# Product of turned probabilities and folded values in three passes over rounded and low parts

## The edit

VW and PT get two parts each: a rounded part of type fp32r, which ACT writes as it wrote the fp32 value before, and a low part, PSUM minus the rounded part, which DVE writes. The product of one chunk becomes three fp32r matmuls in place of one fp32 matmul. DVE makes the four low parts of batch 0's VW ahead of the norm, those of later batches in the tile of their fold, and the low part of PT after it has finished the tile before. PT's low part has one buffer. A bank of MM that held a fold of the values, and TP, are free for TensorE once DVE has written the low part.

```diff
-            st.VW = ar(f"{name}_VW", [P, 2, CHUNKS, D], F32)
+            st.VW = [ar(f"{name}_VW{x}", [P, 2, CHUNKS, D], F32R) for x in "hl"]
...
-            st.PT = ar(f"{name}_PT", [P, 2, CHUNKS, P], F32)
+            st.PT = [ar(f"{name}_PTh", [P, 2, CHUNKS, P], F32R), ar(f"{name}_PTl", [P, 1, CHUNKS, P], F32R)]
...
+            if kind == "v":
+                return st.sig.at("vw_low", n + 1)
             return st.sig.at("mm_read0", act)
...
             def turn(n):
                 if n:
-                    pe.wait_ge(*sg.at("tp_read", n))
+                    pe.wait_ge(*sg.at("pt_low", n))
...
             def project(n):
-                pe.wait_ge(*sg.at("tp_read", n + 1))
+                pe.wait_ge(*sg.at("pt_low", n + 1))
...
                 for j in range(CHUNKS):
-                    mm = pe.matmul(out[:, 0:D], st.PT[:, n % 2, j, :], st.VW[:, b % 2, j, :], start=(j == 0), stop=(j == CHUNKS - 1))
+                    for k, (p, v) in enumerate(((0, 0), (0, 1), (1, 0))):
+                        mm = pe.matmul(out[:, 0:D], st.PT[p][:, 0 if p else n % 2, j, :], st.VW[v][:, b % 2, j, :],
+                                       start=(j == 0 and k == 0), stop=(j == CHUNKS - 1 and k == 2))
...
+            def fold_low(n):
+                b, j, u = n // 4, 2 * (n % 4), st.uses.index(("v", n))
+                dve.wait_ge(*sg.at("mm_read0", sum(k in ("kv", "v", "a") for k, _ in st.uses[:u + 1])))
+                dve.tensor_tensor(st.VW[1][:, b % 2, j:j + 2, :], MM[:, u % 2, :].rearrange("p (j d) -> p j d", j=2),
+                                  st.VW[0][:, b % 2, j:j + 2, :].bitcast(F32), ALU.subtract).then_inc(sg("vw_low"), 1)
+
+            for k in range(4):
+                fold_low(k)
             norm_vector(dve, st.norm)
...
+            def turned_low(n):
+                dve.wait_ge(*sg.at("tp_read", n + 1))
+                if n:
+                    dve.wait_ge(*sg.at("mm_full0", st.uses.index(("out", n - 1)) + 1))
+                dve.tensor_tensor(st.PT[1][:, 0, :, :].rearrange("p j q -> p (j q)"), TP.rearrange("p a q -> p (a q)"),
+                                  st.PT[0][:, n % 2, :, :].rearrange("p j q -> p (j q)").bitcast(F32), ALU.subtract).then_inc(sg("pt_low"), 1)
...
             for n in range(T):
                 weigh(n)
                 if n + 1 < T:
                     lower(n + 1)
...
+                for kind, k in st.plan[n]:
+                    if kind == "v":
+                        fold_low(k)
                 if n:
                     finish(n - 1)
+                turned_low(n)
             finish(T - 1)
```

More of the change, by code:

```diff
@@ L1174, in cross_buffers @@
                 wkv_loaded=16, wq_loaded=16, wo_loaded=16, bo_loaded=16, kbd_done=B, vbd_ready=B, mm_full0=len(kinds),
-                mm_read0=st.act_reads, sc_full0=T, sc_read0=T, tp_full=T, tp_read=T,
+                mm_read0=st.act_reads, pt_low=T, vw_low=4 * B, sc_full0=T, sc_read0=T, tp_full=T, tp_read=T,
                 p_ready=T, exp_done=T, soft_steps=3 * T, x_done=T, bias_added=B, bias_ready=1,
@@ L1291, in project @@
                 assert st.uses[at[0]] == ("out", n)
-                pe.wait_ge(*sg.at("tp_read", n + 1))
+                pe.wait_ge(*sg.at("pt_low", n + 1))
                 b = n // BT
                 if n % BT == 0:
-                    u = st.uses.index(("v", 4 * b + 3))
-                    pe.wait_ge(*sg.at("mm_read0", sum(k in ("kv", "v", "a") for k, _ in st.uses[:u + 1])))
+                    pe.wait_ge(*sg.at("vw_low", 4 * b + 4))
                 for j in range(CHUNKS):
-                    mm = pe.matmul(out[:, 0:D], st.PT[:, n % 2, j, :], st.VW[:, b % 2, j, :], start=(j == 0), stop=(j == CHUNKS - 1))
+                    for k, (p, v) in enumerate(((0, 0), (0, 1), (1, 0))):
+                        mm = pe.matmul(out[:, 0:D], st.PT[p][:, 0 if p else n % 2, j, :], st.VW[v][:, b % 2, j, :],
+                                       start=(j == 0 and k == 0), stop=(j == CHUNKS - 1 and k == 2))
                 end(mm)
@@ L1341, in read @@
                     j = 2 * (n % 4)
-                    ins = act.activation(st.VW[:, b % 2, j:j + 2, :], bank.rearrange("p (j d) -> p j d", j=2), ACT.Copy)
+                    ins = act.activation(st.VW[0][:, b % 2, j:j + 2, :], bank.rearrange("p (j d) -> p j d", j=2), ACT.Copy)
                 ins.then_inc(sg("mm_read0"), 1)
@@ L1365, in fill @@
                     act.wait_ge(*sg.at("mm_full0", st.uses.index(("out", n - 2)) + 1))
-                act.activation(st.PT[:, n % 2, :, :].rearrange("p j q -> p (j q)"), TP.rearrange("p a q -> p (a q)"), ACT.Copy)\
+                act.activation(st.PT[0][:, n % 2, :, :].rearrange("p j q -> p (j q)"), TP.rearrange("p a q -> p (a q)"), ACT.Copy)\
                     .then_inc(sg("tp_read"), 1)
```

## What the kernel has to compute

```python
def _L0_xattn_ref(x, context, ln_gamma, ln_beta, w_q, w_kv, w_out, b_out, gate):
    xn = _layernorm(x, ln_gamma, ln_beta)
    q = (xn @ w_q).reshape(B, SQ, NUM_HEADS, DIM_HEAD)
    k, v = jnp.split(context @ w_kv, 2, axis=-1)      # then split into heads
    scores = jnp.einsum('bqhd,bkhd->bhqk', q * SCALE, k)
    attn = jax.nn.softmax(scores, axis=-1)
    out = jnp.einsum('bhqk,bkhd->bqhd', attn, v).reshape(B, SQ, INNER)
    out = out @ w_out + b_out
    return out * jnp.tanh(gate[0])
x = x + _L0_xattn_ref(_layernorm(x, axis=-1), ctx_1024, ...)
```

## The kernel as it stood

| | |
|---|---|
| median of 3 runs | 2772.63 us (2771.72 to 2772.96) |
| profiled execution, its own time | 2771.39 us |
| profiled execution, span | 2769.6 us |
| PE busy in the span | 2305.3 us (83%) |
| DVE busy | 1381.4 us (50%) |
| ACT busy | 1241.9 us (45%) |
| chain that ended last, PE's share | 78% |
| of that, the product at L1298 | 4% |
| L0x, L1298 from first to last start | 73.7 to 208.1 us |
| L2x, L1298 from first to last start | 1037.8 to 1179.3 us |

### One profiled run, no edit

How to read it: one execution, slowest core, us unless ns; L and a number is a source line. 1 busy time by engine, 2 the same in 40 slices (tenths; PEclk the granted TensorE clock), 3 DMA queues, 4 the chain that set the end, 5 groups by cost and what they waited for, 6 DMA issues and landing times.

```text
span 2769.6 us, 35429 instructions
## 1 busy us (share of the span) xinstructions
PE 2305.3 (83%) x13930; PEld 1859.4 (67%) x13930; DVE 1381.4 (50%) x2229; ACT 1241.9 (45%) x1858; POOL 515.3 (19%) x353
## 2 busy tenths in 40 slices
PE   6994999959333489989999999999796699957995
PEld 4774999837122257678999999898574344337885
DVE  3655666465654445543333333333454454446665
ACT  3432777624144343334444544444442254424663
POOL 1002788500011200000000000000001200007882
PEclk9996999979655689989999999999898698968998
DMA  3004566500200000000000000100000000025564
GB/s 108 1 1 137 205 225 223 171 29 1 95 0 0 0 1 1 0 31 31 16 16 31 31 16 17 55 1 1 1 1 10 1 2 2 4 69 175 200 208 146
DMA packets 52071, 156.58 MB, mean 57 GB/s; under 512 B 13506, under 2 KB 30671, under 8 KB 40016
## 3 DMA queue, kind: packets, MB, share of 16 engines
q0 software_dynamic: 22080, 104.98, 11.2%
q1 hardware_dynamic: 29840, 49.48, 5.3%
HBM read 139.45 MB, written 18.38 MB: 57 GB/s over the span
## 4 chain that ended last, share of the span: by engine, by line
PE 78%; DVE 11%; issue 4%; POOL 3%; ACT 2%; DMA 2%; SPq 1%; DVEq 0%; POOLq 0%; ACTq 0%
PE PS L458 13%; PE PS L436 13%; PE PS L811 10%; PE PS L828 7%; PE PS L1298 4%; PE PS L1273 4%; PE PS L2255 2%; PE PS L1590 2%; PE PS L1610 2%; PE PS L2268 1%; POOL b_qb L1839 1%; PE PS L1285 1%; PE PS L1247 1%; PE PS L2234 1%; PE PS L1578 1%
## 5 line engine op out<-in xcount | busy, mean ns | idle before, releaser
L584 DVE TENSOR_TENSOR L2f_hl<-L2f_h,L2f_hh 128x512 fp32r<-128x512 f32 x256 | 176.8, 691 | 463.5 <-ACT L2f_hh L510 463.5
L507 ACT ACTIVATE L2f_h<-PS,cols 128x512 f32<-128x512 f32 x256 | 175.9, 687 | 373.4 <-PE PS L436 373.4
L458 PE MATMUL PS<-L2f_w2h,L2f_hl 128*128 128x256 f32 x1024 | 290.2, 283 | 0.0
L458 PE MATMUL PS<-L2f_w2l,L2f_hh 128*128 128x256 f32 x1024 | 290.0, 283 | 0.0
L458 PE MATMUL PS<-L2f_w2h,L2f_hh 128*128 128x256 f32 x1024 | 288.5, 282 | 0.0
L436 PE MATMUL PS<-xh,L2f_w1h 128*128 128x512 f32 x512 | 206.1, 403 | 1.7 <-DVE xl L558 1.7
L436 PE MATMUL PS<-xl,L2f_w1h 128*128 128x512 f32 x512 | 203.7, 398 | 0.0
L458 PEld LDWEIGHTS PS<-L2f_w2h,L2f_hh 128*128 128x128 f32 x1024 | 195.4, 191 | 11.8
L458 PEld LDWEIGHTS PS<-L2f_w2l,L2f_hh 128*128 128x128 f32 x1024 | 195.2, 191 | 11.8
L436 PE MATMUL PS<-xh,L2f_w1l 128*128 128x512 f32 x512 | 203.0, 397 | 0.0
L458 PEld LDWEIGHTS PS<-L2f_w2h,L2f_hl 128*128 128x128 f32 x1024 | 196.6, 192 | 0.0
(11 more groups left out here) (501 smaller groups left out, 5938.3 us busy)
## 6 DMA issues: line engine op xcount, KB each, us to landing
Wff<-in_L_w SPq DMA_DIRECT2D x18, 1024.0 KB, 4.8
Wraw<-in_L_wkv SPq DMA_DIRECT2D x2, 2048.0 KB, 9.1
L0f_z<-L0f_back SPq DMA_DIRECT2D x8, 512.0 KB, 7.4
L3f_z<-L3f_back SPq DMA_DIRECT2D x8, 512.0 KB, 7.4
X<-in_x SPq DMA_DIRECT2D x1, 2048.0 KB, 9.0
Wraw<-in_L_wq SPq DMA_DIRECT2D x2, 1024.0 KB, 11.2
Wraw<-in_L_wo SPq DMA_DIRECT2D x2, 1024.0 KB, 13.2
L0f_rows<-L0f_XN SPq DMA_DIRECT2D x4, 512.0 KB, 5.1
```

The lines of the kernel that those rows point to most:

```text
L458: mm = pe.matmul(out, st.hT[hi][:, n % 4, i * P:(i + 1) * P], st.w2[e % 2][wi][:, fc, :], start=(fc == 0 and i % 2 == 0 and k == 0), stop= ...
L507: act.activation(st.h32[:, n % 4, :], PS[:, n % 4, :], ACT.Gelu, bias=bias)
L584: dve.tensor_tensor(st.hT[1][:, n % 4, :], st.h32[:, n % 4, :], st.hT[0][:, n % 4, :].bitcast(F32), ALU.subtract)\
```

## Timing with the edit

Run time went up by 2.0%.

The changed kernel takes 2826.55 us (median of 4 runs, 2824.37 to 2830.32) against 2772.37 us before (4 runs); the ratio is 1.0197, with a 95% interval of 1.0179 to 1.0215. The profiled execution has a span of 2822.6 us, 53.0 us more than before.

A forecast was written before the change was run, and what follows sets the result against it. The prediction took the tiles of L0x and L2x to be bound by TensorE. It summed 2773 us before, 34 for the heads and 7 for the tiles, clock and tails to 2814 us, 8 times in 10 between 2796 and 2830.

The forecast's parts named there:

- The product falls from 3.46 to 2.86 us a tile, 19 us in all: Tiles of L0x and L2x: 24 fp32r matmuls replace the fp32 product, saving 0.6 us a tile over 32 tiles if nothing waits.
- The head costs 19 us in L0x and 15 in L2x: Head of each stage: DVE's statistics start after the last fold instead of beside the folds; together 34 us more.
- DVE's work in the tiles, the clock and the tails turn the product's gain into about 7 us of net loss: Tiles: DVE's added 1.23 us subtraction and TensorE's waits for low parts, with clock and two tails, cost some 7 us more.
- The 12 that fold values: Tiles folding values: TensorE waits for the scores' subtraction and a fold's low part before its product; about 1 us more each.
- The 12 that fold keys: Tiles of L0x and L2x that fold keys: 0.7 us less each.
- Little in the last tiles: The last 8 tiles, after those that fold values or keys, were expected to change little.
- The rest of the kernel was taken as unchanged: Outside L0x and L2x: the sum 2773 + 34 + 7 us holds no separate term for it.
- Not slower, if the norm's delay were hidden: 29 us less against some 28: Whole kernel: norm's delay mostly hidden, product at full clock without waits, about 2771 us; chances 0.05 faster, 0.03 within 0.2%.

## Afterwards

### Why the prediction was right, and which step of it failed

The forecast was 2814 us and slower; 2826.55 us were measured, against 2772.37 before. Below, the head of a stage runs from TensorE's first key matmul to its first scores, and the tiles from there to the last update of X. The largest single cause of the slowdown is the one the forecast named: DVE computes the norm's statistics only after the low parts of the folded values, so 5.24 us of statistics, 1.18 of aggregation and GpSimd's chain stand behind TensorE's folds in place of beside them. Of the 53.0 us by which the profiled execution grew, 32.7 lie in the two heads. By whole times it is about half: with the statistics moved ahead of the low parts, and nothing else, the ratio to before fell from 1.0197 to 1.0105, and with the statistics late in the kernel before, and nothing else, the time rose by 1.03% (0.72 to 1.33), its heads at 100.6 us against the changed kernel's 101.1. The second cause is DVE's low parts in the tiles: leaving them out as well took the kernel with the early statistics from 2803.3 to 2764.1 us, 27.0 us of it in the tiles, where the faster product gives 15.1.

Point by point:

- *The product falls from 3.46 to 2.86 us a tile, 19 us in all.* 2.88 us was measured wherever TensorE did not wait. With the low parts left out of the tiles and the statistics first, the kernel took 2764.1 us against 2776.0 before, and the tiles of both stages together were 15.1 us shorter than before. The 19 counted every tile in full flow; in that kernel the first tile of each stage, from scores to first product, was 3.3 us longer than before in L0x and 2.1 in L2x.
- *The head costs 19 us in L0x and 15 in L2x.* 20.1 and 12.6 us, 32.7 for 34. In L2x the kernel before folded its keys at a lower clock in the profiled execution (5.45 us for 3.87); without that it would be 14.2.
- *DVE's work in the tiles, the clock and the tails turn the product's gain into about 7 us of net loss.* This term was too small: the tiles lost 13.3 us. The 12 that fold values were to lose 12 us and lost 8.8 (in L0x, but for the first, 0.8 to 1.0 us each), by the path that was forecast: without the values' low parts in the tiles their period in L0x went from 10.5 to 8.92 us. The 12 that fold keys were to gain 8.4 us; four of them lie ahead of the stage's first product, and the other eight gained 3.6, as 0.3 to 0.6 us each in place of 0.7. A product that had to wait takes 3.14 in place of 2.88 us, and what comes after it starts later. *Little in the last tiles* is the step that failed: they lost 3.6 us, 3.3 of them in L0x. A chain that was overlooked bounds them. ACT takes the next tile's exponential ahead of the copy of the turned probabilities, DVE can make their low part only from that copy, and the next division stands behind it on DVE. That loop takes 8.35 us; the last tiles of L0x had 7.80 before, those of L2x 8.20. The first tiles, from scores to first product, grew by the same chain, from 19.3 to 22.0 us in L0x and from 19.7 to 21.5 in L2x, 4.5 us that the forecast did not list. So errors of both signs met in this term.
- *The rest of the kernel was taken as unchanged.* Outside the two stages the profiled execution took 6.9 us more. No run isolates this. Over the six profiled kernels that part lies between 2379.7 and 2395.4 us with no change to its instructions, so it may be scatter between executions; it stays open. These 6.9 us and the 6.3 that the tiles lost beyond the forecast, less the 1.3 that the heads lost short of it, are nearly all of the distance from 2814.
- *Not slower, if the norm's delay were hidden: 29 us less against some 28.* The 29 does not follow from the product's 0.6 us a tile, which over 32 tiles is 19, and 15.1 were measured. Nor was the norm's delay hidden: the heads lost 32.7 us.

That true fp32 is four passes through the array is what the Trainium skill states, in "FP8 and Floating Point Precision", section "TensorE Precision Notes". No run here shows the passes one by one; 3.46 us over eight chunks and four passes would be 0.108 us a pass, near the 0.120 us of one fp32r matmul of the same shape (2.88 us over 24). Three of these cost 83% of the fp32 product rather than 75%.

### What to carry to other kernels

An instruction that waits for a late event holds everything behind it on its engine: work that ran free beside another engine must be issued ahead of it. Here, putting the statistics ahead of four subtractions took 23.6 us off the two heads, the stretches ahead of the first scores, where the faster product could give 15.1. When a second engine has to read a PSUM bank, the bank's release moves into that engine's order too, so what stands ahead of the reader must be added to the wait: here 1.6 us in a tile that folds values in full flow (10.50 less 8.92), and about 14 us in all. Before one says that an added step is hidden, its loop is to be closed over all engines: here the loop through DVE and ACT took 8.35 us in the last tiles, where TensorE's tile alone took 7.22.

### What the runs showed of the hardware

TensorE's clock fell when the head left it idle. The windows of the changed kernel's PE in L0x (us, busy and matmuls, granted clock, DMA share, GB/s) show 1.00, which is 2.4 GHz, while it folds, and 0.50, which is 1.2 GHz, after the folds have ended at about 45 us; TensorE's turns of the normalised rows then ran at 0.50, where before they ran at 1.00 from 44 to 52 us.

```profile
44.00:48.00 4.00, 1.12 (x6) 1.00 0.00 0
48.00:52.00 4.00, 0.00 (x0) 0.72 0.00 0
52.00:56.00 4.00, 0.00 (x0) 0.50 0.00 0
...
60.00:64.00 4.00, 1.44 (x6) 0.50 0.00 0
```

That only two levels occur is what the Trainium skill states in "TensorE: Matmul & The Clock Gate", section "What's actually happening". The windows above agree: 1.00, 0.50, and a mean of 0.72 in the one where it fell.

The level was not the same in every execution of the same instructions. The fold of the keys, 32 matmul records behind about 2.2 us in which TensorE idled, took 3.87 us at 1.00 in eight of the twelve heads of these six profiles, and 5.44 to 5.50 us at 0.69 in the other four.
